# Opening loads, operand set-up and second embedding of a vision tower kernel in a new order

**Trace summary.** One profiled execution on the slowest core, in us unless ns is written; L12 is line 12 of the kernel. 1 busy time (PEld: TensorE's weight loads), 2 busy tenths in 40 slices (PEclk: granted clock), 3 DMA queues, 4 the chain that ended last, 5 costly groups with the idle time before them and its releaser, 6 DMA issues.

```text
span 842.6 us, 21475 instructions
## 1 busy us (share of the span) xinstructions
PE 813.4 (97%) x6076; PEld 757.2 (90%) x6076; DVE 676.5 (80%) x2995; ACT 465.8 (55%) x1044; POOL 641.0 (76%) x762
## 2 busy tenths in 40 slices
PE   6999999999999999999999779999999999999994
PEld 6999999999999999999999757888888888888884
DVE  4687888788888888888788878788878887888783
ACT  2334444443344345335434357888788878887883
POOL 0168878887888788778877778888877787778776
PEclk8999999999999999999999899999999999999998
DMA  7535545454444534543541544678787877878771
GB/s 227 174 132 171 188 160 169 148 187 171 151 156 178 180 142 160 204 153 141 195 172 36 149 112 133 218 256 297 238 295 261 295 260 270 289 261 286 250 284 33
DMA packets 69121, 163.94 MB, mean 195 GB/s; under 512 B 10381, under 2 KB 44681, under 8 KB 55746
## 3 DMA queue, kind: packets, MB, share of 16 engines
q1 hardware_dynamic: 55398, 136.67, 47.7%
q0 software_dynamic: 12960, 26.26, 9.5%
q10 hardware_dynamic: 704, 0.40, 0.2%
HBM read 77.48 MB, written 28.84 MB: 126 GB/s over the span
## 4 chain that ended last, share of the span: by engine, by line
PE 94%; DVE 2%; DMA 1%; issue 1%; ACT 1%; POOL 1%; SPq 0%; POOLq 0%; DVEq 0%; ACTq 0%
PE ps_h L517 21%; PE ps_oo L539 6%; PE ps_bu L600 6%; PE ps_oo L542 5%; PE ps_oo L541 5%; PE ps_h L518 5%; PE ps_oo L653 5%; PE ps_oo L650 5%; PE ps_oo L651 5%; PE ps_bu L605 3%; PE ps_rank L682 3%; PE ps_h L673 3%; PE ps_ut L575 3%; PE ps_bu L653 2%; PE ps_bu L651 2%; PE ps_bu L650 2%
## 5 line engine op out<-in xcount | busy, mean ns | idle before, releaser
L1522 POOL DMA_INDIRECT out<-xm,place_i x208 | 249.0, 1197 | 63.3 <-issue 50.5
L1357 POOL DMA_INDIRECT lists<-rows,dest x197 | 198.5, 1008 | 55.5 <-issue 46.3
L789 ACT ACTIVATE u_b<-h_b,nmr,rs 128x128 f32<-128x128 f32 x197 | 81.3, 482 | 251.2 <-DVE nmr L1182 251.2
L517 PE MATMUL ps_h<-wm,xm 128*128 128x128 f32 x1568 | 209.2, 277 | 4.4 <-DMA wt<-pos 4.4
L517 PEld LDWEIGHTS ps_h<-wm,xm 128*128 128x128 f32 x1568 | 193.2, 193 | 4.6 <-issue 4.6
L1315 DVE TENSOR_TENSOR hidden<-xm,hidden 128x512 fp32r<-128x512 f32 x156 | 103.7, 692 | 59.7 <-ACT xm L863 59.7
L1341 POOL TENSOR_TENSOR rows<-ve,half_t 128x8 f32<-128x8 f32 (+1 forms) x50 | 82.1, 1642 | 4.2
L518 PE MATMUL ps_h<-wt,xt 81*128 81x128 f32 x392 | 76.3, 276 | 0.0
L653 PE MATMUL ps_oo<-hidden,w_t 128*128 128x512 f32 x176 | 70.2, 399 | 1.0 <-DVE hidden L1315 0.9
L650 PE MATMUL ps_oo<-hidden,w_t 128*128 128x512 f32 x176 | 69.9, 397 | 0.0
L651 PE MATMUL ps_oo<-hidden,w_t 128*128 128x512 f32 x176 | 69.5, 395 | 0.0
(11 more groups left out here) (283 smaller groups left out, 2185.9 us busy)
## 6 DMA issues: line engine op xcount, KB each, us to landing
w_t<-w_all SPq DMA_DIRECT2D x55, 1024.0 KB, 4.8
xm<-x_main SPq DMA_DIRECT2D x49, 1024.0 KB
xm<-lists SPq DMA_DIRECT2D x44, 264.0 KB, 5.8
xt<-x_tail SPq DMA_DIRECT2D x49, 152.0 KB
out<-xm,place_i POOLq DMA_INDIRECT x208
lists<-rows,dest POOLq DMA_INDIRECT x197, 3.5
raw<-w SPq DMA_DIRECT2D x12, 256.0 KB, 6.1
xm<-lists SPq DMA_DIRECT2D x16, 132.0 KB
```

Source lines behind the costliest of these rows:

```text
L517: pe.matmul(ps_h[:, rows_t], xm[:, XSLOT[q], c, rows_t], wm[:, c, :], start=(c == 0), stop=False)
L789: last = act.activation(u_b[:, t, :], h_b[:, XSLOT[slot(q, 1)], t, :], ACT.Identity, bias=nmr1[:, t:t + 1], scale=rs1[:, t:t + 1])
L1357: pool.indirect_dma_start(out=lists, out_offset=bass.IndirectOffsetOnAxis(ap=dest[:, qs, t:t + 1], axis=0), in_=rows[:, qs, t, R_H:R_H + L ...
L1522: pool.indirect_dma_start(out=out, out_offset=bass.IndirectOffsetOnAxis(ap=place_i[:, v, j:j + 1], axis=0), in_=res[:, v, j, :], in_offset ...
```

**Starting point.**

| what | value |
|---|---|
| median of 3 runs (lowest to highest) | 844.66 us (843.96 to 848.07) |
| profiled execution, its own time / span | 844.43 / 842.6 us |
| TensorE busy | 813.4 us, 97% of the span |
| VectorE / ScalarE / GpSimd busy | 676.5 / 465.8 / 641.0 us |
| chain that ended last, share of TensorE | 94% |
| HBM read, written | 77.48 MB, 28.84 MB |

**Task.**

```python
patches = img.reshape(Bn, C, N_P, P, N_P, P).transpose(0, 2, 4, 1, 3, 5).reshape(Bn, N_P * N_P, IN_DIM)
tokens = jnp.einsum('bsd,hd->bsh', patches, W) + b
h = jnp.concatenate([cls, tokens], axis=1) + pos
# state-space layer on the layernorm of h
lambda_bar = jnp.exp(lam * step)
b_bar = ((lambda_bar - 1.0) / lam)[:, None] * B_c
bu = jnp.einsum('blh,ph->lbp', inputs, b_bar)
states = scan(s -> lambda_bar * s + bu)
h = h + 2.0 * jnp.einsum('lbp,hp->blh', states, C_c).real + D * inputs
# top-1 of 6 experts (gates from the top two), on the layernorm of h
h = h + experts(h)          # 128 -> 512 -> gelu -> 128, scaled by the gate
```

**Patch.** Weights, tails and marks of group 1 are loaded first, then its patches in four loads, one per token; group 2's patches too come per token, each load on a semaphore of its own. The rows of the tail tile are put in another order (80 padded patch rows, then five rows of marks), so that position and bias come in one load. The output matrices and the constants are issued on ScalarE's queue behind the Sin activation; the identity has a load of its own. On TensorE the class token's matmul stands between two halves of the warm-up, the gating set-up goes behind the first embedding, and the second embedding is split around the first state inputs. VectorE measures the class token ahead of the rotation factors and group 1 ahead of the operand products. The diff is cut: left out are declarations, the host arrays' padding, the bodies of `own_stats`, `own_moments` and `own_shift` (the former lines 1155 to 1158, 1166 to 1170 and 1180 to 1183) and renamed waits.

```diff
@@ sync
-                sp.dma_start(xt[MARKS:KX, XSLOT[q], :], x_tail[ix] ...
-                sp.dma_start(wt[0:TQ, XSLOT[q], :], pos[TQ * ix + 1:TQ * ix + 1 + TQ, :] ...
+                sp.dma_start(xt[0:KP, XSLOT[q], :], x_tail[ix] ...
+                sp.dma_start(wt[KP:KX, XSLOT[q], :], pos[ix] ...
-            sp.dma_start(cls2[:], cls).then_inc(cls_landed, 16)
-            sp.dma_start(wg_sb[:], wg).then_inc(wg_landed, 16)
             sp.dma_start(wm[:], w_main).then_inc(w_landed, 16)
-            sp.dma_start(xt[0:MARKS, :, :], marks).then_inc(w_landed, 16)
-            sp.dma_start(wt[TQ:KX, 0, :], w_tail).then_inc(w_landed, 16)
-            load(1, 0)
-            sp.dma_start(cst[:], consts).then_inc(consts_landed, 16)
-            for u in range(1, XB):
-                sp.dma_start(wt[TQ:KX, u, :], w_tail).then_inc(tails_landed, 16)
-            sp.wait_ge(x_landed[0], 48)
-            for q in range(1, U):
+            sp.dma_start(xt[0:KP, 0, :], x_tail[0]).then_inc(w_landed, 16)
+            sp.dma_start(wt[0:KP, 0, :], w_tail).then_inc(w_landed, 16)
+            sp.dma_start(xt[KP:KX, 0, :], marks[:, 0]).then_inc(w_landed, 16)
+            sp.dma_start(wt[KP:KX, 0, :], pos[0]).then_inc(w_landed, 16)
+
+            def load_token(t):
+                sp.dma_start(xm[:, 0, :, t * B:(t + 1) * B], x_main[0][:, :, t * B:(t + 1) * B]).then_inc(x_first[t], 16)
+
+            load_token(0)
+            load_token(1)
+            load_token(2)
+            sp.dma_start(ident, consts[:, C_ID:C_ID + 128]).then_inc(ident_landed, 16)
+            load_token(3)
+            sp.dma_start(xt[KP:KX, 1:XB, :], marks[:, 1:XB]).then_inc(tails_landed, 16)
+            sp.dma_start(wt[0:KP, 1:XB, :], w_tails).then_inc(tails_landed, 16)
+            sp.dma_start(xt[0:KP, 1, :], x_tail[1]).then_inc(tails_landed, 16)
+            sp.dma_start(wt[KP:KX, 1, :], pos[1]).then_inc(tails_landed, 16)
+            for t in range(TQ):
+                sp.dma_start(xm[:, 1, :, t * B:(t + 1) * B], x_main[1][:, :, t * B:(t + 1) * B]).then_inc(x_second[t], 16)
+            for q in range(2, U):
                 load(q + 1, q)
@@ tensor
-            for _ in range(12):
-                pe.matmul(ps_bu[:, 0, 0:128], zeros[:], zeros[:], start=True, stop=True)
+            def keep_busy(n):
+                for _ in range(n):
+                    pe.matmul(ps_bu[:, 0, 0:128], zeros[:], zeros[:], start=True, stop=True)
...
+                    if isinstance(m, int) and m == 1:
+                        pe.wait_ge(x_first[t], 16)
+                    if isinstance(m, int) and m == 2:
+                        pe.wait_ge(x_second[t], 16)
...
-                if opening:
-                    setup_gating()
-                    class_token()
-                    pe.wait_ge(w_landed, 48)
-                if exists(m):
+                if isinstance(m, int) and m == 2:
+                    pe.wait_ge(setup_dve, 5)
+                elif exists(m):
                     embed(m, q)
-                if opening:
-                    setup_operands()
-                if isinstance(m, int) and m == 2:
-                    pe.wait_ge(setup_dve, 4)
...
-                if opening:
-                    setup_own()
-            for q in range(U):
+            keep_busy(6)
+            class_token()
+            keep_busy(6)
+            embed(1, 0)
+            setup_gating()
+            setup_operands()
+            turned_normal(1)
+            embed(2, 1, range(0, 2))
+            inputs(1)
+            setup_own()
+            embed(2, 1, range(2, TQ))
+            for q in range(1, U):
                 step(q + 1, q)
@@ scalar
             act.dma_start(vec[:], vecs).then_inc(vec_landed, 16)
-            act.dma_start(bri, b_ri).then_inc(bc_landed, 16)
-            act.dma_start(rhs_s[:, :, E:PROD], c_ph).then_inc(bc_landed, 16)
-            act.dma_start(chp, c_hp).then_inc(chp_landed, 16)
+            act.dma_start(cls2[:], cls).then_inc(cls_landed, 16)
+            act.dma_start(wg_sb[:], wg).then_inc(wg_landed, 16)
+            act.dma_start(bri, b_ri).then_inc(bri_landed, 16)
...
+            act.wait_ge(cls_summed, 1)
+            act.activation(h_b[:, XSLOT[U - 1], 0, :], ps_h[:, 0:HID], ACT.Copy).then_inc(h_copied, 1)
             act.wait_ge(angles_ready, 1)
             act.activation(lam[:, 8:10], lam[:, 6:8], ACT.Sin).then_inc(setup_act, 1)
-            act.wait_ge(cls_summed, 1)
-            act.activation(h_b[:, XSLOT[U - 1], 0, :], ps_h[:, 0:HID], ACT.Copy).then_inc(h_copied, 1)
+            act.dma_start(chp, c_hp).then_inc(chp_landed, 16)
+            act.dma_start(rhs_s[:, :, E:PROD], c_ph).then_inc(cph_landed, 16)
+            act.dma_start(cst[:, C_TRI:C_PLACE], consts[:, C_TRI:C_PLACE]).then_inc(consts_landed, 16)
+            act.dma_start(cst[:, C_PLACE:C_END], consts[:, C_PLACE:C_END]).then_inc(places_landed, 16)
@@ vector
+            dve.wait_ge(h_copied, 1)
+            dve.bn_stats(st1[:, 0, :], h_b[:, XSLOT[U - 1], 0, :]).then_inc(stats1_parts, 1)
+            dve.wait_ge(stats1_parts, 1)
+            dve.bn_aggr(mv1[:, 0, :], st1[:, 0, :]).then_inc(moments1, 1)
             dve.wait_ge(setup_act, 3)
...
             rotated(bbar[:, 1], bbar[:, 0], col(12), col(13), col(14))
+            dve.sem_inc(setup_dve, 1)
+            dve.wait_ge(setup_pe, 1)
+            tt(rhs_odd[:, PROD:WIDE], wg_sb[:], ps_rank[:, 0:E], ALU.subtract).then_inc(setup_dve, 1)
...
             dve.wait_ge(consts_landed, 16)
             dve.tensor_copy(tri[:], cst[:, C_TRI:C_TRI + 128])
...
-            dve.wait_ge(setup_pe, 1)
-            tt(rhs_odd[:, PROD:WIDE], wg_sb[:], ps_rank[:, 0:E], ALU.subtract).then_inc(setup_dve, 1)
...
                 if isinstance(m, int) and m == 1:
+                    dve.wait_ge(norm1, 1)
+                    own_stats(2, 1)
+                    own_moments(2, 1)
                     setup_products()
+                    own_shift(2)
+                    setup_even()
```

More of the change, by code:

```diff
@@ L65 @@
 MARKS = TQ + 1
-KX = MARKS + KT
+KP = 80
+KX = KP + MARKS
 R_H, R_RS, R_NM, R_GATE, R_PLACE, R_GRS = E, PROD, PROD + 1, PROD + 2, PROD + 3, PROD + 4
@@ L84, with build @@
 C_END = C_PLACE + SEQ
-def build(nc, x_main, x_tail, w_main, w_tail, marks, cls, vecs, pos, b_ri, c_hp, c_ph, wg, w1, w2, consts, out):
+def build(nc, x_main, x_tail, w_main, w_tail, w_tails, marks, cls, vecs, pos, b_ri, c_hp, c_ph, wg, w1, w2, consts, out):
     with ExitStack() as ctx:
@@ L238, in build @@
             sem("consts_landed"), sem("vec_landed"), sem("w_landed"), sem("tails_landed"))
-        bc_landed, wg_landed, chp_landed, cls_landed = (
-            sem("bc_landed"), sem("wg_landed"), sem("chp_landed"), sem("cls_landed"))
+        bri_landed, cph_landed, wg_landed, chp_landed, cls_landed = (
+            sem("bri_landed"), sem("cph_landed"), sem("wg_landed"), sem("chp_landed"), sem("cls_landed"))
+        ident_landed, places_landed, x_first = sem("ident_landed"), sem("places_landed"), [sem(f"x_first{t}") for t in range(TQ)]
+        x_second = [sem(f"x_second{t}") for t in range(TQ)]
         pool_passed, dve_passed = sem("pool_passed"), sem("dve_passed")
@@ L361, in load @@
                              x_main[bass.ds(ix, 1)].rearrange("o p c n -> (o p) c n")).then_inc(x_landed[q], 16)
-                sp.dma_start(xt[MARKS:KX, XSLOT[q], :], x_tail[ix] if isinstance(m, int) else
+                sp.dma_start(xt[0:KP, XSLOT[q], :], x_tail[ix] if isinstance(m, int) else
                              x_tail[bass.ds(ix, 1)].rearrange("o p n -> (o p) n")).then_inc(x_landed[q], 16)
-                sp.dma_start(wt[0:TQ, XSLOT[q], :], pos[TQ * ix + 1:TQ * ix + 1 + TQ, :] if isinstance(m, int) else
-                             pos[bass.ds(ix * TQ + 1, TQ), :]).then_inc(x_landed[q], 16)
@@ L367, in _ @@
-            sp.dma_start(cls2[:], cls).then_inc(cls_landed, 16)
-            sp.dma_start(wg_sb[:], wg).then_inc(wg_landed, 16)
+                sp.dma_start(wt[KP:KX, XSLOT[q], :], pos[ix] if isinstance(m, int) else
+                             pos[bass.ds(ix, 1)].rearrange("o p h -> (o p) h")).then_inc(x_landed[q], 16)
             sp.dma_start(wm[:], w_main).then_inc(w_landed, 16)
-            sp.dma_start(xt[0:MARKS, :, :], marks).then_inc(w_landed, 16)
-            sp.dma_start(wt[TQ:KX, 0, :], w_tail).then_inc(w_landed, 16)
@@ L489, in setup_operands @@
                 pe.wait_ge(setup_dve, 1)
-                pe.wait_ge(consts_landed, 16)
+                pe.wait_ge(ident_landed, 16)
                 for c in range(2):
@@ L496, in setup_operands @@
                 pe.wait_ge(chp_landed, 16)
+                pe.wait_ge(setup_dve, 2)
                 for c in range(2):
@@ L506, in setup_own, with embed @@
                 last.then_inc(setup_pe, 1)
-            def embed(m, q):
-                pe.wait_ge(h_copied, m)
-                pe.wait_ge(x_landed[q], 48 if isinstance(m, int) else iters[0] + 48)
-                if isinstance(m, int) and m == 2:
```

(89 more changed lines are left out.)

**Predicted.** The prediction took the start before the third embedding at 31.31 us as the bound, with TensorE gapless afterwards; starting it at about 24 us gains about 7 us, less a little for a slower clock: 838 us, range 834.5 to 842.

**Effect.** Run time went down by 0.75%.

The kernel after takes 837.93 us (median of 10 runs, 836.86 to 842.23) against 844.38 us of the kernel before (10 runs); the ratio is 0.9925, with a 95% interval of 0.9908 to 0.9943. The profiled execution has a span of 835.8 us against 842.6, so 6.8 us less, and its time is 837.63 us.

A forecast was written before the change was run, and what follows sets the result against it.

The forecast's parts named there:

- about 7 us at the third embedding: Opening on TensorE: the third embedding starts at about 24 instead of 31.3 us, a gain of about 7 us.
- a TensorE without gaps: From the third embedding on, TensorE is busy 9.26 of 9.26 us in the next step, so the gain passes almost whole.
- a little off for a slower clock: Whole kernel: the gain of about 7 us is lessened a little by a slower clock; no size given.
- the idle engine stood at half its clock: TensorE before the change: granted 0.50 of its clock from 12 to 16 us, the first embedding running 7.05 us.
- the term of the forecast that was too small: First embedding on TensorE: partly at the lower clock level, partly paced by tokens, ending near 12 instead of 18.98 us.
- loads would be close, but not last: Loads before the third embedding: some 4.7 MB at about 270 GB/s land by about 19.5 us, before its start near 24.
- The way to end slower: Token loads: 512-byte pieces move 2.1 MB at 105 GB/s, third patch at about 32 us, giving 847 us; slower had chance 0.05.

**Why the prediction was right, and which of its sizes were off.**

The gain was forecast as about 7 us at the third embedding, passed on whole by a TensorE without gaps. The third embedding starts 6.54 us earlier, the span is 6.8 us shorter, the medians 6.45 us (844.38 against 837.93). Between the third embedding and the first idle time of TensorE both kernels are busy for 410.4 us of 410.4, and the rest of the span differs by 0.3 us (400.8 against 401.1), so the passing on is shown, not only argued. That the forecast of 838 us lies within 0.1 us of the measured median is partly luck: the third embedding was forecast for about 24 us and started at 24.77, while the forecast took a little off for a slower clock and the kernel before came out 0.28 us faster in the comparison (844.38 against 844.66).

The main cause is that the first embedding ends at 13.19 instead of 18.98 us, 5.79 us earlier; the new order behind it adds 0.75 us (11.58 instead of 12.33 us from its end to the third embedding). Four experiments divide the 6.54 us, each number from one profiled execution of a kernel. The times bear the order of the parts, but not their sizes, since the intervals of neighbouring kernels overlap:

- With the first patches in one load and everything else changed, 4.13 us remain. The load then lands at 9.12 instead of 11.79 us, which is 2.67 us; the embedding is 0.70 us shorter (6.35 instead of 7.05 us), and 0.75 us come behind it.
- Four more warm-up matmuls beside that load bring 1.34 us more: TensorE is then at its upper level, 2.4 GHz, when the embedding starts. In the kernel before, twenty more matmuls ahead of the embedding, and nothing else, brought 2.03 us and a ratio of 0.9977 (0.9960 to 0.9993).
- The loads by token bring the last 1.07 us, since the embedding starts at 6.60 us and overlaps what is still on its way.
- With the old order on VectorE and TensorE behind the embedding, but all loads as changed, the third embedding starts 1.78 us later, 1.05 of it behind the first embedding and 0.73 from a fourth token's load that landed later in that execution; the ratio is 0.9952 (0.9932 to 0.9971) instead of 0.9925. The gain behind the embedding is counted inside the 4.13 us above, there with 0.75 us against the kernel before.

Point by point. That the idle engine stood at half its clock and the embedding ran slowly was right: 7.05 us before, 4.63 us with TensorE kept busy until the load had landed. It is the part that a few instructions can buy on their own. The first embedding was forecast to end near 12 us, partly at the lower level. It ended at 13.19 for another reason: all its matmuls ran at the upper level (1.12 us for the first eight records), but the fourth token landed only at 11.77 us, behind the identity in its queue, and TensorE waited 1.47 us for it. This is the term of the forecast that was too small, by about 1.2 us. VectorE was to measure the first embedding at about 15 us and did at 15.78. The normalised tokens were forecast near 19.5 us and the third embedding at about 24; they came at 20.64 (18.99 + 1.65) and 24.77. This lateness is that of the fourth token passed on. That loads would be close, but not last, was right for the third group's patches, for which TensorE did not wait; the chain of the kernel after goes into the third embedding from the state inputs (24.03 + 0.74 = 24.77), not from a load. For the first embedding a load was last.

The way to end slower, that loads in pieces of 512 bytes run at 105 GB/s, did not happen: the stretch from 8 to 12 us moved 269 GB/s and the next, almost all in packets of 512 bytes, 300. The 105 GB/s had been read from a slice of the kernel before, 12 to 13.5 us, in which the engines stood idle for half the time (under a tenth of them busy from 12.0 to 12.75 us), so it was no rate of such pieces. Nor do 847 us follow from it: a third patch load that lands at about 32 us comes 0.7 us behind the old start of 31.3, which makes about 845 us. The Trainium skill, "DMA: Bandwidth & Descriptors", section Specifications, gives 512 B as the smallest transfer at line rate; the trace agrees so far that no collapse is seen at 269 and 300 GB/s. Yet the pieces are not free: the last of them landed at 11.77 us, with the identity ahead of it, where the same patches in one load landed at 9.12.

Why the one load lands 2.67 us earlier is settled only in part. Moving the output matrices and the constants away alone did not end the wait earlier (12.04 us): the patches' packets ended 1.43 us earlier, but the tail rows behind them did not. Tail rows and positions ahead of the patches alone gave 0.63 us; both together 0.80 us. Padding the tail rows from 76 to 80 gave 0.28 us, no more than the spread of 0.29 us between three executions of the padded load. The first of the large loads is issued at 0.72 instead of 1.59 us, since two small loads went to the other queue: 0.87 us, worked out from the issue times and not tried alone. If these add up, 0.7 us remain, for which the marks, cut down from five rows of 8 KB, and the joined tail copies are candidates; neither was tried. The Trainium skill, "DMA: Bandwidth & Descriptors", section "Why a DMA increments its semaphore by 16 and not by 1", says that a load issued from these queues is spread over the largest number of engines, up to 16, that divides its rows; 76 rows would use 4 and 80 would use 16. The landing records agree: the five loads ahead of the first patches, two of them such tails, leave 60 records with 80 rows and 38 with 76. With both moves the last four records of the first embedding's loads come 1.45 us behind the others, which fits tail rows that load four engines more than the rest. That this spread is what the new order gains by is not shown, since the unpadded load landed only 0.28 us later.

**What to carry to other kernels.**

Where one engine is busy without a gap for a long stretch, look first at what sets its start: if the rest keeps its length, a microsecond saved there is a microsecond of the whole, and here 6.54 us of start became 6.45 us of time. Order the opening loads by need, and let the work start on the first piece; that start brought the last 1.07 us. Small loads ahead of the large one that the first work waits for are a small matter by themselves: they moved the landing by 0.63 us here, and the time not beyond its interval (a ratio of 0.9995). An engine that idles before its first real work can pay again in its clock, and a warm-up sized to the landing buys that back (2.03 us in the kernel before); one that is too long costs more than it gives: with 22 more warm-up matmuls the third embedding started 2.87 us later than without them.

**What the runs showed of the hardware.**

The clock did not rise at the same point in executions with the same opening. In the kernel after it rose within the second six warm-up matmuls, so that they took 1.61 us where the first six took 2.93; with the same warm-up and only the later order changed, the first eight records of the embedding, at 7.94 us, still took 1.64 us. In the kernel before, 5.30 us of warm-up ran almost wholly at the lower level (24 records, 0.22 us each). So the clock's share of the gain is that of the executions looked at. How far it differs from one to the next was not measured.

The granted clock of a stretch is not always the pace of the matmuls. In the kernel after with one load the stretch from 8 to 12 us shows 1.00:

```profile
8.00:12.00 4.00, 2.89 (x14) 2.78 (x14) 3.65 (x21) 0.00 (x0) 0.00 (x0) 1.00 1.13 254
```

Yet the eight records from 9.25 us took 2.04 us, the pace that the kernel before has at a granted clock of 0.50. Early in an execution the duration of like matmuls is the safer witness.

In two variants of the kernel before, the clock fell a second time, after the short idle times of the operand set-up: with the tail rows first, the second embedding's first eight records took 1.56 and the next 1.92 us instead of 1.05. In the variant with both moves, which has the same idle times, it did not fall. With the tail rows first this gave back most of the 1.5 us by which the first embedding had ended earlier, and the third embedding started only 0.41 us earlier than before.

Like loads do not land at the same point either: the fourth token's load, behind the same opening, landed at 11.77 us in one execution and at 12.49 us in another.
